# Moving the |w| sum ahead of the first mean square, and moving the tile loop's additions and rounding from GpSimd to VectorE

### Which function is being tuned?

```python
# layer 0 feed-forward (stage 2): FP4 weights, root-mean-square norm of the result
h = silu(gate) * up
y = einsum('bsi,hi->bsh', h, w_down)
x = x + tanh(g_ffn[0]) * y / sqrt(mean(y * y, axis=-1) + 1e-6)

# layer 1 context product (tile loop): operands rounded to fp8 and back
x = x + tanh(g_xattn[1]) * (einsum('bmk,bkn->bmn', fp8(layernorm(x)), fp8(ctx)) + bias)

# layer 1 feed-forward (tile loop): ternary weights, rows rounded to whole numbers
def quant_weight(w):
    scale = mean(abs(w)) + 1e-5
    return clip(round(w / scale), -1, 1), scale
def quant_act(x):
    s = max(abs(x), axis=-1) / 127 + 1e-5
    return clip(round(x / s), -128, 127), s
def qlinear(x, w):
    wq, ws = quant_weight(w); xq, xs = quant_act(x)
    return einsum('bsi,oi->bso', xq, wq) * xs * ws
x = x + tanh(g_ffn[1]) * qlinear(silu(qlinear(xn, w_gate)) * qlinear(xn, w_up), w_down)   # xn = layernorm(x)
```

### What was edited?

In stage 2 `all_sums` stands before the first mean square of a block instead of after the first finish and third normalisation; TensorE's sum over the lanes moves from after 6 to after 8 of the 11 strips of the second down product; and the lanes' maximum goes to another PSUM bank than the limit.

In the tile loop VectorE adds the context product and the down product to the residual straight from PSUM, with their scales; ScalarE no longer copies them out and GpSimd no longer adds them. VectorE rounds the quantised tile instead of GpSimd. ScalarE scales the second half of the hidden tile instead of VectorE. The transposes for the context product move to the second half of the PSUM bank of the quantised tile and to between the first two hidden products, and ScalarE's copy of them to after the third SiLU.

```diff
-LIMIT_AT = 6
+LIMIT_AT = 8
...
-    ps_limit, ps_lanes = ps_u[:, 1, 0:P], ps_u[:, 1, P:2 * P]
+    ps_limit, ps_lanes = ps_u[:, 1, 0:P], ps_g[:, 1, 0:P]
... (stage 2, VectorE, end of a block)
+            all_sums(b)
             mean_square(BT * b)
             if b > 0:
                 context_magic(QUANTISED[b][1][0])
...
                 context_rounded(QUANTISED[b][1][0])
-            all_sums(b)
             threshold(b)
... (tile loop, GpSimd)
-            if has(t, looped, 1) and (looped or t > 0):
-                n = t + 1
-                pool.wait_ge(xq32_done, n + 1)
-                at_least(pool, t4_mm, n, looped)
-                pool.tensor_tensor(xq[:], xq32[:], const[:, 4:5].broadcast_to([P, D]), ALU.subtract).then_inc(xq_done, 1)
...
-                pool.tensor_tensor(tile_of(n), tile_of(n), y4[:], ALU.add).then_inc(x4_done, 1)
...
-                pool.tensor_tensor(tile_of(n), tile_of(n), y3[:], ALU.add).then_inc(x3_done, 1)
... (tile loop, ScalarE)
         def whole_numbers(n, half, looped):
-            act.wait_ge(hq32_done, 2 * n + half + 1)
+            act.wait_ge(hq32_act if half else hq32_done, n + 1)
...
-            act.activation(q3t[:].rearrange("p k t -> p (k t)"), ps_h[:, 0:D], ACT.Copy).then_inc(q3t_done, 1)
-
-        def scale_product(n, looped=False):
-            act.wait_ge(y3_mm, n + 1)
-            at_least(act, x3_done, n, looped)
-            act.activation(y3[:], ps_3[:], ACT.Copy, scale=y3_scale[:, 0:1]).then_inc(y3_done, 1)
+            if not isinstance(n, int) or n > 0:
+                act.wait_ge(y3_mm, n)
+            act.activation(q3t[:].rearrange("p k t -> p (k t)"), ps_t[:, D:2 * D], ACT.Copy).then_inc(q3t_done, 1)
+
+        def scale_hidden(n, looped):
+            act.wait_ge(h_abs_step, 5 * n + 5)
+            at_least(act, hq_done, 2 * n, looped)
+            act.activation(hq32[:, 1, :], h[:, 2:4, :].rearrange("p c d -> p (c d)"), ACT.Identity, scale=h_abs[:, 4:5],
+                           bias=const[:, 4:5]).then_inc(hq32_act, 1)
... (step)
+            if last1:
+                scale_hidden(t - 1, looped)
             if now:
                 silu(t, 0, looped)
...
             if now:
                 silu(t, 2, looped)
+            if next2 and (looped or t > 0):
+                copy_for_context(t + 2)
...
-            if last1 and not shared:
-                n = t - 1
-                act.wait_ge(down_scale_done, n + 1)
-                act.wait_ge(y4_mm, n + 1)
-                at_least(act, x4_done, n, looped)
-                act.activation(y4[:], ps_4[:], ACT.Copy, scale=down_scale[:]).then_inc(y4_done, 1)
             if next1 and next2:
                 copy_for_hidden(t + 1)
-            if next2:
-                scale_product(t + 2, looped)
-            if next3:
-                copy_for_context(t + 3)
... (tile loop, TensorE)
         def transpose_for_context(n):
             pe.wait_ge(q3_done, n + 1)
-            transposes(ps_h, q3, KT).then_inc(t3_mm, 1)
+            if not isinstance(n, int) or n > 0:
+                pe.wait_ge(q3t_done, n)
+            transposes(ps_t[:, D:2 * D], q3, KT).then_inc(t3_mm, 1)
...
                 hidden(t, 0, looped)
-                if not looped and t == 0:
-                    transpose_for_context(2)
+                if has(t, looped, 2):
+                    transpose_for_context(t + 2)
                 hidden(t, 1, looped)
...
                 pe.wait_ge(xq_done, n + 1)
+                if looped or n + 1 < NT:
+                    pe.wait_ge(q3t_done, n + 2)
                 transposes(ps_t, xq, KT).then_inc(t4_mm, 1)
...
-                if looped or t != -1:
+                if not looped and t < -1:
                     transpose_for_context(t + 3)
... (tile loop, VectorE)
         def add_context(n):
             dve.wait_ge(biased, n + 1)
-            dve.wait_ge(y3_done, n + 1)
-            dve.tensor_tensor(tile_of(n), tile_of(n), y3[:], ALU.add).then_inc(x3_done, 1)
+            dve.wait_ge(y3_mm, n + 1)
+            dve.scalar_tensor_tensor(tile_of(n), ps_3[:], y3_scale[:, 0:1], tile_of(n), ALU.mult, ALU.add).then_inc(x3_done, 1)
+
+        def add_expert(n):
+            dve.wait_ge(down_scale_done, n + 1)
+            dve.wait_ge(y4_mm, n + 1)
+            dve.scalar_tensor_tensor(tile_of(n), ps_4[:], down_scale[:], tile_of(n), ALU.mult, ALU.add).then_inc(x4_done, 1)
... (step)
             if next1:
                 operand_scales(n, looped)
+                if looped or t > 0:
+                    whole_numbers(n)
...
-                for half in range(2):
-                    at_least(dve, hq_done, 2 * t + half - 1, looped)
-                    dve.tensor_scalar(hq32[:, half, :], h[:, 2 * half:2 * half + 2, :].rearrange("p c d -> p (c d)"),
-                                      h_abs[:, 4:5], INT_MAGIC, ALU.mult, ALU.add).then_inc(hq32_done, 1)
+                at_least(dve, hq_done, 2 * t - 1, looped)
+                dve.tensor_scalar(hq32[:, 0, :], h[:, 0:2, :].rearrange("p c d -> p (c d)"), h_abs[:, 4:5], INT_MAGIC,
+                                  ALU.mult, ALU.add).then_inc(hq32_done, 1)
+            if last1 and (looped or t < NT):
+                add_expert(t - 1)
+            if has(t, looped, 2) and (looped or t >= 0):
+                add_context(t + 2)
```

More of the change, by code:

```diff
@@ L1487, in stages34 @@
     q3t = sb("s4_q3t", [P, KT, P], BF16)
-    y3 = sb("s4_y3", [P, D], F32)
     stats = sb("s4_stats", [P, 6], F32)
@@ L1511, in stages34 @@
     hqt = sb("s4_hqt", [P, 2, I4 // 2], BF16)
-    y4 = sb("s4_y4", [P, D], F32)
     context = core.stage[:, 0:MAT // 2].bitcast(BF16).rearrange("p (b k d) -> p b k d", b=E, k=KT)
@@ L1535, in stages34 @@
     y3_mm = sem("y3_mm")
-    y3_done = sem("y3_done")
     biased = sem("biased")
@@ L1553, in stages34 @@
     y4_mm = sem("y4_mm")
-    y4_done = sem("y4_done")
     x4_done = sem("x4_done")
@@ L1566, in stages34 @@
     hq32_done = sem("hq32_done")
+    hq32_act = sem("hq32_act")
     hq_done = sem("hq_done")
@@ L1638, in step @@
                                    ALU.add).then_inc(biased, 1)
-            if has(t, looped, -1) and (looped or t < NT):
-                n = t - 1
-                pool.wait_ge(y4_done, n + 1)
-                pool.sem_inc(added, 1)
-                pool.tensor_tensor(tile_of(n), tile_of(n), y4[:], ALU.add).then_inc(x4_done, 1)
[L1644 to L1648, removed]
-                pool.tensor_tensor(tile_of(n), tile_of(n), y3[:], ALU.add).then_inc(x3_done, 1)
         run(pool, step)
@@ L1710, in first_steps @@
             scale_for_context(1)
-            act.wait_ge(prepared, PREPARED + 3)
-            scale_product(0)
             normalise(0)
@@ L1717, in first_steps @@
             copy_for_hidden(0)
-            scale_product(1)
         def step(t, looped=False):
@@ L1801, in transpose_hidden @@
             at_least(pe, hqt_done, 2 * n + half, looped)
-            if half == 0 and (looped or n + 3 < NT):
-                pe.wait_ge(q3t_done, n + 4)
             transposes(ps_h, hq[:, half, :], I4 // 2 // P).then_inc(h_mm, 1)
@@ L1824, in step @@
                 n = t - 1
-                at_least(pe, y4_done, n, looped)
+                at_least(pe, x4_done, n, looped)
                 for i in range(I4 // P):
@@ L1842, in step @@
                 pe.wait_ge(q3t_done, n + 1)
-                at_least(pe, y3_done, n, looped)
+                at_least(pe, x3_done, n, looped)
                 for k in range(KT):
@@ L1893, in hidden @@
                 dve.wait_ge(scales_done, 2 * t + 2)
-                at_least(dve, hq32_done, 2 * t, looped)
+                at_least(dve, hq32_done, t, looped)
+            if c == 2:
+                at_least(dve, hq32_act, t, looped)
             dve.scalar_tensor_tensor(h[:, c, :], ps_u[c % 2][:], up_scale[:], sg[:, c % 2, :],
@@ L1935, in whole_numbers @@
             dve.wait_ge(xq32_done, n + 1)
+            if not isinstance(n, int) or n > 0:
+                dve.wait_ge(t4_mm, n)
             dve.tensor_scalar(xq[:], xq32[:], -INT_MAGIC, None, ALU.add).then_inc(xq_done, 1)
@@ L1986, in step @@
             if last1:
-                at_least(dve, y4_done, t - 1, looped)
+                at_least(dve, x4_done, t - 1, looped)
                 if stats1:
@@ L2020, in step @@
                 dve.wait_ge(h_abs_step, 5 * t + 5)
-                for half in range(2):
-                    at_least(dve, hq_done, 2 * t + half - 1, looped)
-                    dve.tensor_scalar(hq32[:, half, :], h[:, 2 * half:2 * half + 2, :].rearrange("p c d -> p (c d)"),
-                                      h_abs[:, 4:5], INT_MAGIC, ALU.mult, ALU.add).then_inc(hq32_done, 1)
+                at_least(dve, hq_done, 2 * t - 1, looped)
[5 more added lines that the diff above has]
+                add_context(t + 2)
         def last_tile():
-            dve.wait_ge(hq32_done, 2 * NT)
+            dve.wait_ge(hq32_act, NT)
             dve.wait_ge(h_mm, 2 * NT - 2)
```

### What does the profiler show before the change?

The page is one execution under the profiler, slowest core; times in us unless marked ns, Lnnn a source line. Parts: engine busy times, 40 slices in busy tenths (PEclk is TensorE's granted clock), DMA queues, the critical chain, the costliest instruction groups (busy, mean ns, idle before and its releaser), DMA issues. The chain is left out here.

```text
span 758.6 us, 11586 instructions
## 1 busy us (share of the span) xinstructions
PE 646.4 (85%) x3402; PEld 299.7 (40%) x3448; DVE 599.1 (79%) x1062; ACT 488.7 (64%) x740; POOL 387.5 (51%) x493
## 2 busy tenths in 40 slices
PE   0699999937996999879996999846899999999997
PEld 0245555413333433334442444312344444444443
DVE  7888888626784978688776888975999999999874
ACT  5378877704985478637853586114687878878873
POOL 3555676413553146522761277223477677677640
PEclk9899999977998999989998999988999999999999
DMA  6555975138855620444025310001000000000001
GB/s 249 166 155 168 288 206 133 51 123 236 207 167 166 202 77 28 126 152 167 2 83 166 112 55 30 1 8 48 1 15 16 28 14 28 14 14 28 14 15 42
DMA packets 23654, 72.05 MB, mean 95 GB/s; under 512 B 3000, under 2 KB 4024, under 8 KB 22968
## 3 DMA queue, kind: packets, MB, share of 16 engines
q1 hardware_dynamic: 18712, 57.32, 23.9%
q0 software_dynamic: 4896, 14.16, 6.7%
HBM read 62.29 MB, written 9.18 MB: 94 GB/s over the span
## 5 line engine op out<-in xcount | busy, mean ns | idle before, releaser
L1109 PE MATMUL s_ps_gu<-s_xt,gu 128*128 128x512 f16 x352 | 135.7, 386 | 6.1 <-DVE s_ps_gu L1237 3.0
L1110 PE MATMUL s_ps_gu<-s_xt,gu 128*128 128x512 f16 x352 | 135.2, 384 | 0.0
L1237 DVE TENSOR_TENSOR s_ps_gu<-s_ps_gu,gu_ratio 128x1024 f32<-128x1024 f32 x44 | 54.1, 1230 | 30.1 <-PE s_ps_gu L1110 30.1
L998 ACT ACTIVATE s_ps_gu<-s_ps_gu,gu_ratio 128x512 f32<-128x512 f32 x88 | 58.1, 660 | 19.6 <-PE s_ps_gu L1110 19.6
L1150 PE MATMUL s_ps_gu<-down_hi,s_hh 128*128 128x512 bf16 x167 | 65.7, 393 | 3.4 <-DVE resid L1341 2.6
L1151 PE MATMUL s_ps_gu<-down_lo,s_hh 128*128 128x512 bf16 x173 | 67.8, 392 | 0.5
L1152 PE MATMUL s_ps_gu<-down_hi,s_hl 128*128 128x512 bf16 x173 | 67.6, 391 | 0.2
L1786 PE MATMUL s_ps_g<-tern,s_xqt 128*128 128x512 fp8e4 x256 | 65.7, 379 | 1.0 <-ACT s_xqt L1702 0.9
L921 POOL CAST s_hh<-s_h 128x512 bf16<-128x512 f32 x44 | 40.3, 915 | 51.1 <-DVE s_h L1245 51.1
L1786 PE MATMUL s_ps_u<-tern,s_xqt 128*128 128x512 fp8e4 x256 | 65.7, 379 | 0.0
L1109 PEld LDWEIGHTS s_ps_gu<-s_xt,gu 128*128 128x128 bf16 x352 | 34.5, 98 | 72.8 <-ACT s_ps_gu L1003 17.4
(11 more groups left out here) (284 smaller groups left out, 1573.0 us busy)
## 6 DMA issues: line engine op xcount, KB each, us to landing
stage<-staged SPq DMA_DIRECT2D x52, 512.0 KB, 4.0
s_last_slot<-staged SPq DMA_DIRECT2D x12, 512.0 KB, 3.7
tern<-packed SPq DMA_DIRECT2D x11, 512.0 KB
stage<-ctx_t SPq DMA_DIRECT2D x4, 1024.0 KB, 10.0
out<-resid SPq DMA_DIRECT2D x16, 256.0 KB, 2.0
resid<-x SPq DMA_DIRECT2D x3, 1024.0 KB, 12.2
resid<-rows_after_experts POOLq DMA_DIRECT2D x3, 1024.0 KB, 13.2
tern<-packed SPq DMA_DIRECT2D x8, 352.0 KB
```

The costliest lines, as they stand in the source:

```text
L998: act.activation(ps_g[:, f % BANKS, :], ps_g[:, f % BANKS, :], ACT.Copy, scale=core.gu_ratio[:, f, k:k + 1])\
L1109: pe.matmul(bank, core.gu[:, cols], x_hi, start=(k == 0), stop=False, skip_group_check=True)
L1110: return pe.matmul(bank, core.gu[:, cols], x_lo, start=False, stop=True, skip_group_check=True)
L1237: dve.tensor_tensor(ps_gu[:, f % BANKS], ps_gu[:, f % BANKS], ratio, ALU.mult).then_inc(scaled_by_dve, 1)
```

### How long did it take before?

| what | value |
| --- | --- |
| time, median of 3 runs | 763.14 us (762.48 to 763.44) |
| the profiled execution, its time and its span | 760.37 us, 758.6 us |
| granted clock, mean | 0.959 |
| busy: TensorE / VectorE / ScalarE / GpSimd | 85% / 79% / 64% / 51% of the span |
| one tile in the loop, from its first hidden product on VectorE to the next tile's (631.36 to 645.15 us) | 13.79 us |
| VectorE's rounding of the quantised tile, done so in the first steps (L1936) | 0.42 us |

### What was expected?

The prediction took TensorE's waits for the sum at stage-2 block ends and VectorE in the tile loop as bounds. Gains of 7.3, 4.5 and 1 us made 12.8 us off 763.14 us: 750.3 us, range 742 to 757 us.

### Faster or slower?

New time over old: 0.989, so faster.

| | before | after |
| --- | --- | --- |
| median of the runs | 762.81 us (759.96 to 763.44) | 752.22 us (751.93 to 752.45) |
| profiled execution, its span | 760.37 us, 758.6 us | 751.93 us, 750.2 us |
| granted clock, mean | 0.959 | 0.97 |

The ratio is 0.989, with a 95% interval of 0.9867 to 0.9912: by the medians the change made the kernel about 10.6 us faster.

The account below looks back on a forecast made before the run.

Parts of the forecast that it names:

- the two ends: At the two ends of the tile loop: a gain of 1 us in all, beside the gain per tile.
- The stage-2 step: Stage-2 block ends: TensorE's 18.5 us wait for the sum goes; gain about 7.3 us, as VectorE's rounding chain binds next.
- The tile-loop step: Tile loop: VectorE's work and holds shrink, less new waits; gain 0.35 us a tile, 4.5 us over thirteen tiles.
- The strongest way to the other side: Tile loop: rounding and ScalarE's scaling both land in the row-maximum-to-next-tile chain; 0.7 us a tile slower, 765 us; slower 0.04.

### Why was the prediction right in sum and wrong in the tile loop?

The prediction was 750.3 us within 742 to 757 us; the kernel took 752.22 us against 762.81 us before, a gain of 10.6 us where 12.8 us were forecast. The sum came out better than its terms, and part of that is luck: in the two traces stage 2 gave 6.25 us for a forecast of 7.3 us, the tile loop lost 0.41 us where 4.5 us were to be gained, and the two ends gave 2.1 us for a forecast of 1 us, 7.9 us in all. The rest of the 10.6 us is within the spread of the kernel before, whose four runs lie up to 3.5 us apart.

**The main cause is the early sum in stage 2.** VectorE used to add up |w| only after the first finished tile of a block, and TensorE and then VectorE's own rounding waited for it. With the stage-2 part alone (the sum ahead of the block's first mean square, and used two strips later) the kernel took 753.78 us beside 761.06 us for the kernel before, 7.3 us less; with the tile-loop part alone it took 759.7 us, 1.4 us less. With the sum early but its use still after six strips it took 753.49 us, so it is the place of the addition in VectorE's list and not the later use that counts.

**The stage-2 step was right in its mechanism and its discount, with two of its three terms too high.** The prediction said that TensorE's waits of 18.5 us for the sum would go, but that only about 7.3 us would come out, because VectorE's rounding of the weight pieces binds next: 1.3 us in the first block and about 3 us in each of the next two. The traces have 0.34, 2.39 and 3.23 us from block to block, 6.25 us over the whole stage; that the medians of the part alone have just 7.3 us is chance. The wait turned into another: TensorE's waits for the finish of a tile rose from 2.6 to 12.2 us. In the third block VectorE lost waits of 0.68, 1.95 and 0.45 us. In the second block its wait for the second mean square had been 1.46 us, and not the third block's 1.95 us, which the prediction took for both. In the first block VectorE had only the 0.68 us wait for the limit to lose. The prediction also left out that the first rounding of a weight piece, now earlier, would run beside a subtraction of GpSimd: it took 1.35 us in the first block and 1.16 us in the other two, in place of 0.75 us. In the first block that gave back 0.60 us, nearly the whole wait.

**The tile-loop step failed, in size.** Forecast were 0.35 us a tile, 4.5 us in all. Eleven tiles of the loop gave 0.04 us each, 13.82 to 13.78 us, and the tile ahead of these lost 0.91 us: about nothing in sum. The prices were right: the tiny maximum fell to 0.16 us, the one scaling left to 0.75 us, and the additions from PSUM cost 0.74 us each. What was mis-sized is what the prediction set against them: of 1.04 us a tile less work for VectorE it took off 0.69 us for new waits and for the hold together (an operation of VectorE is held when it stands until an operation of GpSimd beside it ends). They took 1.21 us, while the work itself fell by 1.25 us (with the hold out of the way VectorE was busy for 127.11 us in eleven tiles, against 140.88 us before).

The larger part is the hold, 0.65 us, which the prediction named only as a possibility. GpSimd's bias addition had run beside the tiny maximum and held it 0.76 us; with two additions and a rounding gone from GpSimd's list it came earlier and ran beside the new rounding instead, which took 1.07 us in place of 0.42. The row maximum, the reciprocal and the next tile stand behind it. With the bias addition put off until VectorE had scaled the hidden half, the rounding took 0.42 us, a tile 13.13 us, and the kernel 743.95 us: 0.65 us a tile, as much as the hold. The other 0.56 us a tile is idle time of VectorE, 17.3 us in eleven tiles where it was 11.2 us. The waits listed for it are 4.2 us for its own addition of the context product, which the prediction did not have, and 2.7 us for ScalarE's SiLU, which it had. So the loop's gain was there, 0.69 us a tile with the bias addition out of the way, and was given back by one GpSimd operation at the wrong moment.

That an operation of GpSimd and one of VectorE hold each other is also in the Trainium skill, in "SBUF — State Buffer", section "SBUF: two separate sides": the two share a pair of SBUF ports, and whichever starts first has it for its whole instruction, VectorE where it runs in a two-port mode or, against a GpSimd operation that reads SBUF, where it has two SBUF inputs. The traces agree where the prediction needed it: the rounding, from SBUF to SBUF, took 1.07 us beside the bias addition and 0.42 us without, while the addition with one input in PSUM took 0.74 us in either case.

**The two ends gave more than forecast.** Expected was 1 us. The tiles from the twelfth on gave 1.08 us, and the same with the tile-loop part alone (44.53 us before, 43.45 us in both). The first steps gave 1.00 us in these two traces, but two other runs with the old loop took 39.99 and 40.08 us there where the profiled run of the kernel before took 40.57 us, so about half of that is spread.

**The strongest way to the other side did not come about.** The prediction's fear was a loop slower by 0.7 us a tile through the held rounding and ScalarE's scaling. The hold did come, at 0.65 us, and it took nearly what the loop had saved elsewhere. ScalarE's new scaling of the second hidden half takes 1.25 us ahead of the first SiLU; how much of VectorE's 2.7 us wait for SiLU is due to it is not shown, as no run took it away.

### What carries over to other kernels?

When an engine waits long for a small result, look at what stands ahead of that result in its producer's list; moving it to where the producer is idle costs next to nothing, but the gain is what the next chain leaves, to be read from that chain's own idle times (in the third block 3.2 us of a wait of 6.9 us). When operations leave GpSimd, what remains in its list starts earlier, and when a wait of VectorE goes, so do VectorE's operations: look up which of the two lists' operations will then run side by side, and if VectorE's is held, put the GpSimd operation off to a place where nothing that it holds is on the chain. One added wait in GpSimd's list was worth 8 us here, nearly as much as the whole change.

### What did the runs show of the hardware that was not expected?

Length alone does not decide the hold. Beside GpSimd's bias addition a maximum of one element per partition, from two operands in SBUF, was held for 0.76 us and the rounding of 512 elements per partition for 0.65 us, while an addition of 512 elements with one operand in PSUM stayed at its 0.74 us and VectorE's scalings of one element per partition (L1927) at their 0.20 us. In stage 2 GpSimd's subtraction held the first rounding of a weight piece for 0.41 to 0.60 us.

TensorE's granted clock followed its waits. In the stretch between the strips of the third and fourth block it was 0.92 of full speed with a wait of 6.91 us in it, and 1.00, which is 2.4 GHz, when the longest wait there was 1.87 us. In the first block, where a wait of 5.06 us came in place of one of 4.70 us, matmuls right behind either took 0.61 to 0.63 us instead of 0.38, and the stretch had 0.96 after 0.92. In the tile loop's first tile, which lost 0.91 us by the change, TensorE waited 1.98 us for ScalarE's rounding of the hidden tile; its next two groups of four matmuls took 1.91 and 1.80 us instead of 1.03 us, and the tile had 0.88 instead of 1.00. With the bias addition put off the wait there was 1.27 us, the clock 1.00 and the tile 12.97 us instead of 13.71 us. What of that tile's loss is the clock's is not shown.
